# Token tiles 8 to 15 transposed by DMA instead of by TensorE

## The edit

Tiles 0 to 7 (`NTP = 8`) go through TensorE as before. For tiles 8 to 15, SyncE issues two DMA transposes for each tile, straight from `xnn` to `xnT`; the list `START` keeps its places for these tiles, but TensorE transposes nothing there and ScalarE and VectorE empty nothing. The units wait for the DMAs' semaphores `dTx` in place of `aT` and `vT`, and a `xnn` buffer is free when the DMAs that read it have landed.

```
+NTP = 8
+        dTx = [sem(f"dTx{i}") for i in range(3)]
 unit_step, V:
-                                e.wait_ge(aT, 2 * c + 2)
-                                e.wait_ge(vT, 2 * c + 2)
+                                e.wait_ge(aT, min(2 * c + 2, NTP))
+                                e.wait_ge(vT, min(2 * c + 2, NTP))
+                                for t in range(NTP, 2 * c + 2):
+                                    e.wait_ge(dTx[t % 3], 32 * ((t - NTP) // 3 + 1))
 unit_step, K and Q: the same with 4 * c + 4
 TensorE's walk of START:
-                    if ev == "T":
+                    if ev == "T" and x < NTP:
                         transpose_tile(x)
-                    else:
+                    elif ev == "U":
 normalize:
-                    if t >= 3:
+                    if t >= NTP + 3:
+                        e.wait_ge(dTx[t % 3], 32 * ((t - 3 - NTP) // 3 + 1))
+                    elif t >= 3:
                         e.wait_ge(pT, 2 * (t - 3) + 2)
 ScalarE's walk of START:
-                        if ev == "T":
+                        if ev == "T" and x < NTP:
                             evac_first_half(x)
 VectorE's walk of START:
-                        if ev == "T":
+                        if ev == "T" and x < NTP:
                             evac_second_half(x)
 SyncE:
+                def transpose_by_dma(t):
+                    e.wait_ge(aN, t + 1)
+                    for hf in range(2):
+                        e.dma_start_transpose(bass.AP(xnT, 8 * hf * S + t * 128, [[NT * S, 128], [S, 8], [1, 128]]),
+                                              XN[t % 3][:, 1024 * hf:1024 * hf + 1024]).then_inc(dTx[t % 3], 16)
 SyncE, in the loop over the loads of x, behind the load of tile t:
+                    if t - 4 >= NTP:
+                        transpose_by_dma(t - 4)
+                for t in range(NT - 4, NT):
+                    transpose_by_dma(t)
                 load_wf(0)
 load_wf(0) waits for the last three of dTx too
```

More of the change, by code:

```diff
@@ L153 @@
 NS = len(START)
+NTP = 8
+assert all(ev_ == "U" or x_ < NTP or k_ > START.index(("T", NTP - 1)) for k_, (ev_, x_) in enumerate(START))
 def start_tile(k):
@@ L346, in unit_step @@
                             if u < NSTART:
-                                e.wait_ge(aT, 4 * c + 4)
-                                e.wait_ge(vT, 4 * c + 4)
+                                e.wait_ge(aT, min(4 * c + 4, NTP))
+                                e.wait_ge(vT, min(4 * c + 4, NTP))
+                                for t in range(NTP, 4 * c + 4):
+                                    e.wait_ge(dTx[t % 3], 32 * ((t - NTP) // 3 + 1))
                         w = wk if kind == "K" else wq
@@ L740, in _ @@
                         ev, x = START[k]
-                        if ev == "T":
+                        if ev == "T" and x < NTP:
                             evac_second_half(x)
-                        elif UNITS[x][0] in ("K", "Q"):
+                        elif ev == "U" and UNITS[x][0] in ("K", "Q"):
                             rotate(x)
@@ L826, in load_wf @@
                         e.wait_ge(aN, NT)
-                        e.wait_ge(pT, 2 * NT)
+                        e.wait_ge(pT, 2 * NTP)
+                        for t in range(NT - 3, NT):
+                            e.wait_ge(dTx[t % 3], 32 * ((t - NTP) // 3 + 1))
                     if k >= 2 and k - 2 < NQ:
```

## The computation

```
xn = layernorm(x)                       # x: (8, 2048, 2048), one batch entry for each core
q, k, v = xn @ wq, xn @ wk, xn @ wv     # 16 heads of 128; rope on q and k
attn = softmax(causal(q @ k.T / sqrt(128))) @ v
w_t = clip(round(weight / mean(abs(weight))), -1, 1) * mean(abs(weight))
out = x + attn @ wo + (xn @ w_t.T + bias)
```

## The kernel as it stood

| | |
|---|---|
| time, median of 3 runs | 1490.05 us (1488.75 to 1490.68) |
| the profiled execution's own time | 1491.23 us |
| its span, slowest core | 1489.5 us (the 8 cores: 1476.4 to 1489.5 us) |
| TensorE matmul busy | 1405.7 us, 94% of the span |
| VectorE, ScalarE, GpSimd busy | 764.1, 586.7, 113.4 us |
| chain that ended last | TensorE 80%, VectorE 8%, DMA 6%, issue 4% |
| TensorE busy, slices of 37 us, from the start | 2, 6, 7, 7, then 9 to the end |

### Its profile

The page is one execution under the profiler, slowest core; times in us unless marked ns, Lnnn a source line. Parts: engine busy times, 40 slices in busy tenths (PEclk is TensorE's granted clock), DMA queues, the critical chain, the costliest instruction groups (busy, mean ns, idle before and its releaser), DMA issues.

```text
span 1489.5 us, 24473 instructions; the slowest of 8 cores (1476.4 to 1489.5 us)
## 1 busy us (share of the span) xinstructions
PE 1405.7 (94%) x7842; PEld 767.5 (52%) x7986; DVE 764.1 (51%) x1301; ACT 586.7 (39%) x771; POOL 113.4 (8%) x96
## 2 busy tenths in 40 slices
PE   2677999999999999999999999999999999999998
PEld 1444674474475466466457447544444444444444
DVE  3556437736746855986995886774420110110121
ACT  3444366666666555555555555554310000000000
POOL 0000000000000000000000000000011121121132
PEclk9979999999999999999999999999999999999999
DMA  8851723435344224397377566227664353455253
GB/s 209 189 184 33 98 64 93 79 94 113 80 92 101 38 47 72 85 155 150 75 135 146 107 128 128 58 90 180 161 190 144 82 151 113 96 133 118 85 155 128
DMA packets 173562, 170.58 MB, mean 115 GB/s; under 512 B 72448, under 2 KB 138112, under 8 KB 171392
## 3 DMA queue, kind: packets, MB, share of 16 engines
q1 hardware_dynamic: 104848, 113.17, 27.8%
q0 software_dynamic: 57792, 33.56, 17.5%
q10 hardware_dynamic: 10800, 22.29, 4.0%
HBM read 157.45 MB, written 36.70 MB: 130 GB/s over the span
## 4 chain that ended last, share of the span: by engine, by line
PE 80%; DVE 8%; DMA 6%; issue 4%; ACT 1%; DVEq 0%; ACTq 0%; SPq 0%; POOLq 0%
PE pj L350 22%; PE pj L340 14%; PE sc L467 7%; PE sc L450 6%; PE pj L467 4%; PE pv L467 4%; PE pj L330 3%; PE pv L450 3%; PE pj L450 3%; DVE tt L648 2%; PE sc L384 2%; PE pv L408 2%; PE pv L407 2%; PE sc L383 2%; DMA wk_s<-wk 2%
## 5 line engine op out<-in xcount | busy, mean ns | idle before, releaser
L551 ACT ACTIVATE et<-sc,bias 128x1024 bf16<-128x1024 f32 x320 | 315.2, 985 | 252.0 <-PE sc L384 154.2
L340 PE MATMUL pj<-wv_s,xnT 128*128 128x256 bf16 x2048 | 246.8, 274 | 11.9 <-ACT xnT L502 8.9
L350 PE MATMUL pj<-xnT,wk_s 128*128 128x512 bf16 x1000 | 241.1, 381 | 13.0 <-ACT xnT L502 11.9
L350 PE MATMUL pj<-xnT,wq_s 128*128 128x512 bf16 x999 | 242.8, 383 | 1.3 <-issue 0.2
L340 PEld LDWEIGHTS pj<-wv_s,xnT 128*128 128x128 bf16 x2048 | 200.3, 98 | 56.0 <-issue 12.8
L648 DVE TENSOR_TENSOR tt<-rr,tab_s 128x1024 bf16<-128x1024 bf16 x128 | 156.9, 1226 | 13.3
L350 PEld LDWEIGHTS pj<-xnT,wk_s 128*128 128x128 bf16 x1024 | 99.7, 98 | 123.8 <-issue 14.9
L350 PEld LDWEIGHTS pj<-xnT,wq_s 128*128 128x128 bf16 x1024 | 100.3, 99 | 115.1 <-issue 4.1
L668 DVE TENSOR_TENSOR acc<-acc,et 128x1024 f32<-128x1024 f32 x96 | 117.4, 1222 | 48.6 <-ACT et L551 47.5
L734 DVE TENSOR_TENSOR ob<-sc,xa 128x512 f32<-128x512 f32 x32 | 22.1, 692 | 185.1 <-PE sc L467 185.1
L789 POOL TENSOR_TENSOR xa<-xa,bs 128x512 f32<-128x512 f32 x64 | 80.9, 1264 | 358.3 <-DMA xa<-x 237.7
(11 more groups left out here) (97 smaller groups left out, 1518.3 us busy)
## 6 DMA issues: line engine op xcount, KB each, us to landing
wst<-wf SPq DMA_DIRECT2D x64, 512.0 KB, 4.5
xst<-x SPq DMA_DIRECT2D x16, 1024.0 KB, 7.7
xa<-x SPq DMA_DIRECT2D x64, 256.0 KB, 4.1
y<-ob ACTq DMA_DIRECT2D x64, 256.0 KB, 3.9
wk_s<-wk POOLq DMA_DIRECT2D x8, 1024.0 KB, 11.7
wv_s<-wv POOLq DMA_DIRECT2D x8, 1024.0 KB, 10.9
wq_s<-wq POOLq DMA_DIRECT2D x8, 1024.0 KB, 11.6
wtT_scr<-wtT SPq DMA_DIRECT2D x32, 256.0 KB, 3.4
```

The lines of the kernel that those rows point to most:

```text
L340: mm = e.matmul(bank[:, (k // 16) * 256:(k // 16 + 1) * 256], cols(xnT, eb * S + tile * 128, 128, NT * S), cols(wv, eb * 256, 256, NT * 25 ...
L350: mm = e.matmul(bank[:, :], cols(w, s * 256 + (a % 2) * 128, 128, NT * 256), cols(xnT, s * S + c * 512, 512, NT * S), start=(s == 0), stop ...
L551: e.activation(out=ET[x % NET][:, 0:n], in_=sc[:, 0:n], func=AF.Exp, scale=INV_SQRT_D, bias=bias3[:, :]).then_inc(aE, 1)
```

## On the chip

Run time went down by 0.6%.

| | before | after |
|---|---|---|
| time, median of 4 runs each on the same chip | 1490.34 us (1488.75 to 1490.68) | 1481.1 us (1480.49 to 1481.78) |
| the profiled execution's own time | 1491.23 us | 1480.49 us |
| its span, slowest core | 1489.5 us | 1478.9 us (the 8 cores: 1466.4 to 1478.9 us) |
| VectorE, ScalarE busy | 764.1, 586.7 us | 758.5, 579.2 us |
| from the first exponential to the span's end, median of the 8 cores | 1311.8 us | 1310.7 us |

The ratio of after to before is 0.994, with a 95% interval of 0.9923 to 0.9957: faster by 9.2 us. VectorE and ScalarE are busy 5.6 and 7.5 us less, as the copies that are gone suggest. TensorE's busy time is no guide here: it fell by 1.0 us only, but the trace before lacks some matmul records (7842 of them beside 7986 weight loads; after, 7858 of each).

What follows compares the result with a forecast made beforehand. TensorE was taken as the limit from 200 us, the in-order walk of VectorE and ScalarE between 90 and 143 us. Two savings of 5 us, about 10 us together, passed to the end, gave 1481 us, between 1474 and 1492.

Steps and rivals of the forecast that it cites:

- VectorE's copies lie on the chain, ScalarE's mostly do not; 5 us.: Start stage, 90 to 143 us: removing VectorE's copies (5.4 us) and ScalarE's (8.1 us, mostly off the chain) saves 5 us.
- Unit 16 can start once unit 14 is emptied, unit 17 right behind the normalization; another 5 us.: End of start stage: without tile 15's transpose, unit 17 starts at about 144.3 in place of 149.7 us, saving 5 us.
- The DMA transposes are hidden.: Start stage: two DMA transposes for a tile land in perhaps 5 us, 10 behind a load, before unit 19 reads tile 15.
- the slower rival: Start stage: DMA transposes run serially, 10.7 us each; tile 15 lands near 160 us, total about 1496 us; slower: chance 0.13.

## Review

### Why the prediction was right

**The main cause.** The kernel is 9.2 us faster because the start stage ends 9.2 us earlier (from the emptying of unit 5 to the first exponential: 91.17 us before, 81.96 after, slowest cores), and TensorE, which limits everything behind it, hands that on (first exponential to end: 1311.8 and 1310.7 us, medians of the cores). The 9.2 us are two terms. The first part of the stretch, up to the start of tile 15's normalization, is 4.4 us shorter, because ScalarE and VectorE no longer copy transposed halves out of PSUM between the units that they empty and rotate. The second part, from there to the first exponential, is 4.8 us shorter, because TensorE no longer has to wait for tile 15 before it runs units 16 and 17. On the slowest core, about 1.7 us of the second term are TensorE's lower clock behind that wait. TensorE's own transposes, the obvious saving, are worth nothing as work: with 128 transposes put back on TensorE without a wait for data, the stage was as short as without them, 81.9 to 82.0 us. Only tile 15's counted, since TensorE did it after a wait and ahead of the next units.

**"VectorE's copies lie on the chain, ScalarE's mostly do not; 5 us."** Right, and slightly large: it was 4.4. With both copies put back and no transpose on TensorE, the first part was 57.76 us, that of the kernel before; with VectorE's alone 56.57, against 53.39 without any. So VectorE's 5.4 us of copies cost 3.2 and ScalarE's 8.1 us cost 1.2. Of VectorE's eight copies, three stand in the chain of waits before:

```profile
90.46 0.67 DVE xnT L633
...
97.91 0.67 DVE xnT L633
...
111.61 0.68 DVE xnT L633
```

That is 2.0 us; by which way the others cost 1.2 us more was not followed.

**"Unit 16 can start once unit 14 is emptied, unit 17 right behind the normalization; another 5 us."** Right: 4.8 us. With tile 15 alone put back on TensorE the second part grew from 28.5 to between 33.4 and 33.6 us. Unit 17 was put 2.8 us behind the start of tile 15's normalization (144.3 against 141.54); it starts 3.5 behind it. Of the second term, 1.7 us is not the wait but the clock. On core 6 of the kernel before, from which the prediction read its rows, tile 15's transposes and units 16 and 17 took 9.46 us, at a granted clock of 0.57 over the transposes (143.8 to 145.8 us) and 0.81 over unit 16 (145.8 to 150.3). On core 1 of the same run they took 7.79 us, at 1.00. Core 6 first:

```profile
143.89 1.72 PE L310 MATMUL tp<-idn_s,xnn 128*128 128x128 bf16 x16 [2.61 <-ACT xnn L497]
145.83 7.68 PE L350 MATMUL pj<-xnT,wq_s 128*128 128x512 bf16 x31 [0.22 <-issue]
153.35 7.15 PE L340 MATMUL pj<-wv_s,xnT 128*128 128x256 bf16 x64
```

```profile
141.91 1.05 PE L310 MATMUL tp<-idn_s,xnn 128*128 128x128 bf16 x16 [2.01 <-ACT xnn L497]
142.80 7.07 PE L350 MATMUL pj<-xnT,wq_s 128*128 128x512 bf16 x32
149.70 7.15 PE L340 MATMUL pj<-wv_s,xnT 128*128 128x256 bf16 x64
```

The second parts of these cores differ by as much, 33.42 and 31.75 us; so on core 1 the second term is 3.2 us (and the first 5.0, as the clock was low there earlier). The prediction had taken the transposes and units at their traced length on core 6, so the clock's share was inside its 5 us without being named: that this term came out so near is in part luck.

**"The DMA transposes are hidden."** Right. They landed after 5.2 us in the median and 7.6 at most, later than the 3.3 (median) of the same form in the attention stage before, and well short of the 10.7 on which the slower rival stood. That rival (transposes one after the other, 10.7 us each) needed tile 15 at about 160 us; it was there by 143.0, and unit 19, the first to read it, started at 146.7.

The Trainium skill, "VectorE: DVE Perf Modes", section "The three transpose paths", gives 390 ns for a 128 x 128 bf16 block on TensorE and 1309 ns by DMA, and its rules for kernel authors prefer TensorE where a PSUM destination will do. This case's trace agrees that the DMA is the slower path for a block (8 blocks land in 5.2 us; 16 spare transposes on TensorE took 0.89 us), and differs from the rule: the DMA was the better choice, because the PSUM destination cost two copies on engines that paced the stage (4.4 us), and the last tile's place in TensorE's order the rest.

### What to carry to other kernels

Price a removed step by the engine that paces the stage, not by the engine that does the step: the transposes' 8 to 11 us on TensorE were free but for the last tile's, and the 13.5 us of small copies behind them, on engines busy 39 and 51% of the span, cost 4.4. An instruction that waits in TensorE's order also holds back the ready ones behind it: before, unit 14's bank was empty at 138.3 us, and unit 16 started at 145.83, behind tile 15's transposes. Handing this one late tile to a DMA whose result is needed some 7 us later was worth as much as all the copies. The Trainium skill, "DMA: Bandwidth & Descriptors", section "Rules for kernel authors", says to issue a DMA early and to wait for its semaphore late; the trace agrees, since transposes with 5.2 us of latency delayed nothing here.

### What the runs showed of the hardware

Whether a short wait also costs TensorE its clock differed between cores of one run. Where it did, behind the wait for tile 15 or ahead of unit 17, the cost was the same each time: the second part was longer by 1.67 us before (33.42 against 31.75), by 1.68 with both copies put back (31.12 against 29.44), and by 1.69 with VectorE's copies alone (30.21 against 28.52). The granted clock of such a stretch, 0.57 to 0.81, is a mean of two levels: 0.50 (1.2 GHz), as over tile 13's transposes before, and 1.00 (2.4 GHz).

The length of the wait alone does not decide it. With both copies put back, unit 17 came after a wait of 3.1 to 3.2 us on all eight cores; on core 6 the granted clock behind it was 0.68, and six cores took 31.12 to 31.17 us, while cores 1 and 3 took 29.44 at 1.00. In the kernel after, with waits of 0.3 to 1.9 us at that place, all eight took 28.52 to 28.57 us.

In two kernels, the cores that kept the clock were those on which it had been low for longer just before. Before, TensorE waited 4.9 us for tile 13 on every core and then did its transposes at 0.50. On cores 1, 3, 4 and 7 unit 14 took 5.4 to 5.7 us, the wait for tile 15 was 2.0 us, and the clock stayed at 1.00 behind it; on the other four unit 14 took 3.7 to 4.2 us, the wait was 2.5 to 2.6 us, and the clock fell again. The longer unit 14 also shows in the first part: on core 1 ScalarE waited 0.58 us for it before it emptied its bank, on core 6 not at all, and the first parts are 58.43 and 57.75 us. With VectorE's copies alone put back, the wait ahead of unit 17 was 2.2 us on every core; cores 3 and 7, where units 14 and 15 had run at 1.00 (3.61 us each), lost the clock behind it, and the other six, where the two had taken 8.5 to 8.8 us, kept it. With both copies put back this does not tell the cores apart (8.3 to 8.8 us on all), so what decides on which core it happens was not found.
